# Image 1's last quad scored by single products, nine turned quads, and 25 GpSimd multiplications in image 1

**Profiler page.** One profiled execution on the slowest core, in us unless ns is written; L12 is line 12 of the kernel. 1 busy time (PEld: TensorE's weight loads), 2 busy tenths in 40 slices (PEclk: granted clock), 3 DMA queues, 4 the chain that ended last, 5 costly groups with the idle time before them and its releaser, 6 DMA issues.

```text
span 168.7 us, 2909 instructions; the slowest of 8 cores (166.3 to 168.7 us)
## 1 busy us (share of the span) xinstructions
PE 128.1 (76%) x960; PEld 70.3 (42%) x960; DVE 140.8 (83%) x272; ACT 103.0 (61%) x173; POOL 134.7 (80%) x124
## 2 busy tenths in 40 slices
PE   4296586569779999999999989399988687575700
PEld 1011010015133258488743877049565456262500
DVE  4187889969999998989987997959999998988731
ACT  3545457376258971641565697459699899896300
POOL 4757989838969996084519999859999999999991
PEclk9999999999999999999999999969999999999585
DMA  4999999999999940000000065065029287778696
GB/s 122 261 303 317 330 344 342 332 346 321 312 347 321 319 174 7 0 0 4 0 2 4 0 280 218 0 278 223 2 105 389 99 344 309 307 258 363 264 342 212
DMA packets 7430, 35.84 MB, mean 212 GB/s; under 512 B 886, under 2 KB 1911, under 8 KB 3704
## 3 DMA queue, kind: packets, MB, share of 16 engines
q1 hardware_dynamic: 7416, 35.67, 59.7%
HBM read 18.89 MB, written 16.78 MB: 211 GB/s over the span
## 4 chain that ended last, share of the span: by engine, by line
POOL 23%; PE 19%; DVE 18%; issue 15%; DMA 15%; SPq 4%; ACT 3%; POOLq 1%; DVEq 0%; ACTq 0%
DMA xs<-x 15%; POOL xs L438 7%; POOL xs L427 5%; PE bank L618 4%; POOL prods L416 4%; PE bank L683 4%; POOL prods L420 4%; PE bank L609 3%; PE bank L712 3%; DVE scores L832 3%; SPq L306 2%; PE bank L603 2%; DVE xs L1004 2%; DVE xs L987 2%; DVE scores L867 1%
## 5 line engine op out<-in xcount | busy, mean ns | idle before, releaser
L388 POOL TENSOR_TENSOR prods<-xs,wq_all 128x512 f32<-128x512 f32 x42 | 52.4, 1282 | 8.9 <-DMA xs<-x 4.8
L460 ACT ACTIVATE ring<-xs 128x1024 f32<-128x1024 f32 x32 | 32.4, 1050 | 19.1 <-DMA xs<-x 18.9
L832 DVE TENSOR_REDUCE scores<-prods 128x32 f32<-128x512 f32 (+1 forms) x48 | 39.1, 853 | 2.9 <-POOL prods L388 2.9
L438 POOL TENSOR_TENSOR xs<-xs,prods 128x512 f32<-128x512 f32 x21 | 28.1, 1354 | 0.1
L522 ACT ACTIVATE ring<-bank,wcol,ucol 128x512 f32<-128x512 f32 x32 | 24.1, 769 | 6.2 <-PE bank L755 4.0
L987 DVE SCALAR_TENSOR_TENSOR xs<-bank,gate,xs 128x512 f32<-128x512 f32 x32 | 23.2, 743 | 3.6 <-ACT gate L539 2.0
L427 POOL TENSOR_TENSOR xs<-xs,prods 128x512 f32<-128x512 f32 x15 | 20.9, 1395 | 5.5 <-ACT prods L571 5.5
L786 PE MATMUL bank<-ident,ring 128*128 128x128 f32 x128 | 20.9, 294 | 4.3 <-DVE xs L987 4.3
L603 PE MATMUL bank<-xs,ones 128*32 128x512 f32 x128 | 18.7, 658 | 6.3 <-DMA xs<-x 6.3
L967 DVE CUSTOM_DVE_ANT_0 junk<-xs,bank,wk_all 128x512 bf16<-128x512 f32 x32 | 23.0, 738 | 0.0
L609 PE MATMUL bank<-ring,ones 128*32 128x512 f32 x128 | 17.8, 630 | 6.0 <-ACT ring L460 5.9
(11 more groups left out here) (137 smaller groups left out, 167.1 us busy)
## 6 DMA issues: line engine op xcount, KB each, us to landing
xs<-x SPq DMA_DIRECT2D x15, 1024.0 KB, 20.5
out<-xs SPq DMA_DIRECT2D x14, 1024.0 KB, 4.3
out<-xs SPq DMA_DIRECT2D x8, 256.0 KB, 3.0
xs<-x SPq DMA_DIRECT2D x2, 512.0 KB, 4.9
wv<-ch_wv_w SPq DMA_DIRECT2D x1, 512.0 KB, 33.5
wz<-ch_wz_w SPq DMA_DIRECT2D x1, 512.0 KB, 30.6
wq<-sp_wq_w SPq DMA_DIRECT2D x1, 512.0 KB, 19.3
wv2t<-sp_wv_w_t SPq DMA_DIRECT2D x1, 512.0 KB, 21.3
```

The lines of the kernel that those rows point to most:

```text
L388: g.tensor_tensor(prods[:, n % 2 * QUAD + t, :], xs[:, image, q * QUAD + t, :], wq_all[:], ALU.mult).then_inc(multiplied, 1)
L438: g.tensor_tensor(dst, dst, shift_slot(n), ALU.add).then_inc(shifted, 1)
L460: s.activation(ring[:, at:at + 2, :], xs[:, image, q * QUAD + 2 * half:q * QUAD + 2 * half + 2, :], ACT.Square).then_inc(squared, 1)
L832: v.tensor_reduce(scores[:, image, first:first + step, 0:GROUPS], prods[:, at + lo:at + lo + step, :].rearrange("p t (g e) -> p t g e", e= ...
```

**Starting point.**

| what | before |
|---|---|
| time, median of three | 171.42 us |
| the profiled execution's own time | 170.4 us |
| its span | 168.7 us |
| TensorE busy | 128.1 us (76%) |
| VectorE busy | 140.8 us (83%) |
| ScalarE busy | 103.0 us (61%) |
| GpSimd busy | 134.7 us (80%) |
| GpSimd products for scoring (L388) | 42, 52.4 us |
| VectorE products for scoring (L822) | 22, 14.5 us |
| VectorE reductions of them (L832) | 48, 39.1 us |

**Reference program.**

```python
y = gn(x)                                    # 32 groups of 16 channels, per image
prob = softmax(y @ ch_wq_w + ch_wq_b)        # over the 4096 tokens: "scores", "logits"
z = layernorm((prob @ (y @ ch_wv_w + ch_wv_b)) @ ch_wz_w + ch_wz_b) * gamma + beta
c = sigmoid(z)                               # one factor for each channel
q = softmax(mean(c * y @ sp_wq_w + sp_wq_b))
s = sigmoid((c * y @ sp_wv_w + sp_wv_b) @ q)  # one factor for each token
out = x + s * c * y
```

**Modification.** The last quad of image 1 no longer has its products reduced by group. Once the deviations of image 1 are known, VectorE builds one row wq * (reciprocal deviation) for all channels in wq's PSUM bank, and for each of the quad's four tiles one multiplication with sum writes the logit directly. Seven quads of image 1 are scored as before, with 25 of their 28 tiles multiplied by GpSimd and three by VectorE. Quad 4 of image 0 goes from aaaa to cccd, quads 3 and 7 of image 1 go to aaaa: nine turned quads and seven others. The weighing and the reduction to logits in image 1 cover 28 tiles. GpSimd's direct products wait for 60 scored tiles instead of 64. All four plans are new.

```diff
--- before.py
+++ after.py
@@ -38,13 +38,15 @@
 
 
 KINDS = (
-    ("ccdd", "aaaa", "bccc", "aaaa", "aaaa", "bbcd", "aaaa", "cccd"),
-    ("aaaa", "bcdd", "aaaa", "bccd", "aaaa", "ccdd", "aaaa", "bcdd"),
+    ("ccdd", "aaaa", "bccc", "aaaa", "cccd", "bbcd", "aaaa", "cccd"),
+    ("aaaa", "bcdd", "aaaa", "aaaa", "aaaa", "ccdd", "aaaa", "aaaa"),
 )
 TURNED = [(i, q) for i in range(IMAGES) for q in range(QUADS) if KINDS[i][q] == "aaaa"]
 LAID = [(i, q) for i in range(IMAGES) for q in range(QUADS) if KINDS[i][q] != "aaaa"]
 
-POOLED = ((3, 2, 3, 2, 3, 2, 3, 2), (3, 3, 3, 2, 3, 3, 3, 2))
+POOLED = ((3, 2, 3, 2, 3, 2, 3, 2), (3, 4, 3, 4, 3, 4, 4, 0))
+
+LATE = (0, 1)
 
 ADDED = (2, 1)
 
@@ -74,22 +76,21 @@
 
 PLANS = dict(
     pe=(
-        "8L w 8L c 3L 2c 3L c L 3c L 5c 4L c 2L c t c t c 2L 2c 2t c C c 2t 2C x c x C 2t b 5C x 3C 2b t b C x t b t "
-        "C 2b C t b C t x 2C x t b C t C b t C b x b x 2t b 2t 2b t x b x t b 3t b x 2b x 2t 3b 2t b t x b x t b t 2b "
-        "2x 4b"
+        "6L w 11L c 2L 2c 3L c L 4c L 4c L c 2L c t c L c 4L 2c 2t C c 2C t c 2t c x 2t C x b 8C x b t b C b x C t C "
+        "2t C t b x 2b t b C x 2b 2C t 2b 2t C t C t x t x b x b 2t 2b x b t b t 2b 2t x 2t x b t x 2b t b x 2b 2t b "
+        "t b x t x t b t 2b x b x 4b"
     ),
     dve=(
-        "7L w 12L w 4L 2c 2L c 3L 2c 14L c 8L c 4L c 3L c L c L c L c C L C c 2L c L C 6L c C c C 7r h f C 2e r 2f r "
-        "f C r h r f m C r f C f C f 2C m e C r h r m C r f r C f C e r f r f r h r f r 2f r e r h r f r f e m f r 2f "
-        "h r f m 2f 3r f e r h r 2f e 2f e h f m f e 2f e"
+        "9L w L w 12L c L c 2L c 3L 4c 16L 2c L c 2L c 3L c L c 2L c 2L C c C 2L C 2L c 3y c 2y 3C c r C 2r h 3r C e "
+        "r f r e 2r 2f C f r m C 2r C h r C f r C f C f e f C h 2r 4f C r m 2C 2r m r h f 2r f e 2f h r 2f r 2f e r e "
+        "m h 2r f e 3f h 3f e f e h 4f h 4f"
     ),
     act=(
-        "18L c 4L 2c 3L 2w 3L w L c 3L w c 2k C 2c 3k g k 2C k n k 3n 2g n C n k 2n k g 2n k 5n k C n k 2n g 2C n k n "
-        "g k 2n k n g 3n 2k g 2k 3n g 2k g k n k 2n g 2n k n g n 2k 3n k n k 2n g k g k 2n k n g 2n g 3n"
+        "19L c 3L 2c w 3L w 2L c L w 2L w 2L c k 2c k C 4k g 2C k n k n g 4n C g k 5n 2k g k 3n C 3n k g k n C g 2n C "
+        "k 3n 2k 2n k n k g n k g 5n g n 2k g 2n 2k n 2k n g n 2k g 4n g n 2k g k n k g k n k g 2k 2g"
     ),
     pool=(
-        "20L c 20L 2c L C L 3d m 3d m 2s 2d m 2s m C s m 2s C s d m 2d m s 2d m d 2s m d s d s d m d 2s 2m 2s d 2m 2s "
-        "2d m 2s d"
+        "22L c 18L c 5L C c 8d 2m d 2s 2m d s C m 3s 2m s C s d m 2s d s 2m 2s m s m d s d s m s m 4d m 2s"
     ),
 )
 
@@ -170,6 +171,7 @@
         cols = sb("cols", [P, IMAGES, 2 * J])
         half_rs = sb("half_rs", [P, IMAGES, J])
         logits = sb("logits", [P, IMAGES, TILES])
+        score_const = sb("score_const", [P, IMAGES])
         lmax = sb("lmax", [P, IMAGES])
         neg_max = sb("neg_max", [P, IMAGES])
 
@@ -225,8 +227,9 @@
         (made, cleared, wq_spread, wq_kept, wq_summed, bias, bias_ps, wz_summed, wz_meaned, centred) = (
             sem(n) for n in ("made", "cleared", "wq_spread", "wq_kept", "wq_summed", "bias", "bias_ps", "wz_summed",
                              "wz_meaned", "centred"))
-        (squared, summed_x, summed_sq, multiplied, multiplied_v, scored) = (
-            sem(n) for n in ("squared", "summed_x", "summed_sq", "multiplied", "multiplied_v", "scored"))
+        (squared, summed_x, summed_sq, multiplied, multiplied_v, scored, score_row, scored_late) = (
+            sem(n) for n in ("squared", "summed_x", "summed_sq", "multiplied", "multiplied_v", "scored", "score_row",
+                             "scored_late"))
         (turned, kept, dotted, dots_kept, gate_ps, summed, tanhed_a, gated_a, returned, finished_a) = (
             sem(n) for n in ("turned", "kept", "dotted", "dots_kept", "gate_ps", "summed", "tanhed_a", "gated_a",
                              "returned", "finished_a"))
@@ -270,6 +273,9 @@
 
         def weights_of(tile):
             return prob[:, tile:tile + (SW - 1) * APART + 1:APART]
+
+        def early_tiles(image):
+            return TILES - QUAD * LATE[image]
 
         def shift_slot(n):
             return prods[:, n % SHIFTS, :]
@@ -376,7 +382,7 @@
             def multiply():
                 pool.wait_ge(wq_kept, 1)
                 for image in range(IMAGES):
-                    for q in range(QUADS):
+                    for q in range(QUADS - LATE[image]):
                         n = quad_no(image, q)
                         for t in range(POOLED[image][q]):
                             pool.wait_ge(loaded[image][q], 16)
@@ -409,7 +415,7 @@
             def direct():
                 for n, (image, q, t) in enumerate(DIRECT):
                     pool.wait_ge(ev["shift_row"], image + 1)
-                    pool.wait_ge(scored, TILES * IMAGES)
+                    pool.wait_ge(scored, sum(map(early_tiles, range(IMAGES))))
                     if n >= DIRECTS:
                         pool.wait_ge(finished_d, n - DIRECTS + 1)
                     dst = direct_slot(n)
@@ -759,7 +765,8 @@
 
             def dots():
 
-                pe.wait_ge(scored, TILES * IMAGES)
+                pe.wait_ge(scored, sum(map(early_tiles, range(IMAGES))))
+                pe.wait_ge(scored_late, QUAD * sum(LATE))
                 for k, (image, q) in enumerate(TURNED):
                     if k:
                         pe.wait_ge(summed, k)
@@ -812,13 +819,15 @@
                 dve.wait_ge(scores_set, 1)
                 dve.wait_ge(wq_kept, 1)
                 for image in range(IMAGES):
-                    for q in range(QUADS):
+                    for q in range(QUADS - LATE[image]):
                         n = quad_no(image, q)
                         at = n % 2 * QUAD
                         dve.wait_ge(loaded[image][q], 16)
                         if n == 0:
                             dve.wait_ge(loaded_rest, 16)
                         for t in range(POOLED[image][q], QUAD):
+                            if n > 1:
+                                dve.wait_ge(scored, QUAD * (n - 2) + t + 1)
                             v.tensor_tensor(prods[:, at + t, :], xs[:, image, q * QUAD + t, :], wq_ps[:], ALU.mult
                                             ).then_inc(multiplied_v, 1)
                             own += 1
@@ -863,18 +872,24 @@
                                        ).then_inc(ev["var"], 1)
                 yield
                 dve.wait_ge(ev["rows_ps"], image + 1)
-                dve.wait_ge(scored, TILES * (image + 1))
-                v.tensor_tensor(scores[:, image, :, :], scores[:, image, :, :],
+                tiles = slice(0, early_tiles(image))
+                dve.wait_ge(scored, sum(map(early_tiles, range(image + 1))))
+                v.tensor_tensor(scores[:, image, tiles, :], scores[:, image, tiles, :],
                                 at[:, ROWS_AT + GROUPS:ROWS_AT + 2 * GROUPS + 1].unsqueeze(1).to_broadcast(
-                                    [P, TILES, GROUPS + 1]), ALU.mult).then_inc(ev["weighed_s"], 1)
+                                    [P, early_tiles(image), GROUPS + 1]), ALU.mult).then_inc(ev["weighed_s"], 1)
 
                 v.tensor_tensor(picked[:, image, :, :],
                                 at[:, ROWS_AT:ROWS_AT + 2 * GROUPS].rearrange("p (k e) -> p k e", e=PER),
                                 member[:].unsqueeze(1).to_broadcast([P, 2 * J, PER]), ALU.mult).then_inc(ev["masked"], 1)
                 dve.wait_ge(ev["weighed_s"], image + 1)
-                v.tensor_reduce(logits[:, image, :], scores[:, image, :, :], AX.X, ALU.add).then_inc(ev["logits"], 1)
+                v.tensor_reduce(logits[:, image, tiles], scores[:, image, tiles, :], AX.X, ALU.add
+                                ).then_inc(ev["logits"], 1)
+                yield
                 dve.wait_ge(ev["logits"], image + 1)
+                if LATE[image]:
+                    dve.wait_ge(scored_late, QUAD * LATE[image])
                 v.tensor_reduce(lmax[:, image:image + 1], logits[:, image, :], AX.X, ALU.max).then_inc(ev["lmax"], 1)
+                yield
                 dve.wait_ge(ev["masked"], image + 1)
                 v.tensor_reduce(cols[:, image, :], picked[:, image, :, :], AX.X, ALU.add).then_inc(ev["cols"], 1)
                 dve.wait_ge(ev["cols"], image + 1)
@@ -955,6 +970,32 @@
                 v.tensor_scalar(key_bias[:, image:image + 1], small[:, CONST_AT:CONST_AT + 1], ainv[:], 0.5, ALU.mult,
                                 ALU.mult).then_inc(ev["key_bias"], 1)
                 yield
+
+            def score_late():
+
+                image = IMAGES - 1
+                at = early[image]
+                dve.wait_ge(ev["rows_ps"], image + 1)
+                own = sum(QUAD - n for i in range(IMAGES) for n in POOLED[i][0:QUADS - LATE[i]])
+                if own:
+                    dve.wait_ge(multiplied_v, own)
```

(19 more changed lines are left out.)

**Outcome.** New time over old: 1.0276, so slower.

The changed kernel is slower: 177.95 us in the median of its four executions against 171.38 us, and the ratio is 1.0276 with a 95% interval of 1.0205 to 1.0346. By the ratio the change costs some 4.7 us.

What follows compares the result with a forecast made beforehand. The prediction took GpSimd to bound the kernel after scoring: 8 us less finishing against 3.8 us more scoring, net 4.3 to 8.1 us, about half the middle off for other engines' waits, about 4 us left: 167.3 us, range 163.5 to 171.8 us.

Steps and rivals of the forecast that it cites:

- GpSimd bounds the finishing: After scoring: GpSimd sets the time, its four lines busy 71.4 us, 93% of 76.7 us from 92 us on.
- six operations fewer: Finishing: GpSimd's operations fall from 58 to 52, at about 1.35 us each, 8 us off.
- 3.8 us for more multiplications: Scoring: three more GpSimd multiplications at 1.28 us cost 3.8 us together, partly fitting into its waits for VectorE.
- a net 4.3 to 8.1 us: GpSimd over scoring and finishing: between 8.1 - 3.8 = 4.3 us and 8.1 us less work.
- half of the middle: Finishing: about half the middle of GpSimd's net saving goes to waits for VectorE and TensorE, leaving about 4 us.
- The rival: End of kernel: image 1's logits wait for four single products, turned quads queue on TensorE and VectorE; 173.5 us, slower 0.15.
- VectorE no longer holds GpSimd up in scoring: Scoring: VectorE drops seven multiplications and four reductions, takes four single products of about 0.74 us, and delays GpSimd less.

**Why the prediction was wrong.**

It forecast 167.3 us, 4 us faster; measured was 2.8% slower, about 176 us. **The main cause: the chain of small steps of image 1 delivers its key (the vector from which that image's token gates are computed) 5.9 us later, at 123.6 us instead of 117.7 us in the medians of eight cores, and the end of this kernel keeps its distance to that key.** From key to end it is 50.6 us before the change and 48.6 us after it, so a key that is 5.9 us late and a remainder that is 2 us shorter make about 4 us of loss.

Point by point (a quad is four tiles of 128 tokens, 1 MB; turned tiles are those that TensorE transposes for finishing and back):

- *GpSimd bounds the finishing, and six operations fewer take 8 us from it, 3.8 us for more multiplications aside.* The size was right: GpSimd's last operation came at 159.1 us instead of 164.8 us, 5.7 us sooner in spite of its later start, and from key to last finished tile it is 42.3 us instead of 48.0 us. The picture of the end was a little too strong: GpSimd's additions and multiplications were 60% of the chain of waits in the last 28.7 us before the change, beside 24% in which nothing visible was waited for.
- *Of a net 4.3 to 8.1 us, about half of the middle goes to waits of the other engines, and about 4 us are left.* Half of the middle is 3.1 us, so the 4 us forecast were already 1 us more than this rule gives. But the step that failed is the term that the sum did not have: it took the start of image 1's finishing as fixed, at no cost. The start came 5.9 us later, for two reasons.
  - *The new order.* Counted from image 0's channel gate, which is at 68.5 us before and 68.6 us after in the median, and on cores with the full clock from there on, the key comes after 48.0 us before the change (three cores) and after 52.3 us in the changed kernel with two filler matmuls more (one core): 4.3 us. Of it 2.8 us are there at the maximum of the logits. Before the change VectorE went from the last sum over image 0's key straight to the weighing, at 79.1 us on core 1:

```profile
75.86 1.87 DVE L832 TENSOR_REDUCE scores<-prods 128x32 f32<-128x512 f32 x3 [0.28 <-POOL prods L388]
77.65 0.21 DVE L944 SCALAR_TENSOR_TENSOR vcol<-bank,ainv,ucol 128x4 f32<-128x4 f32 x1
77.78 0.21 DVE L946 TENSOR_SCALAR key<-bank,ainv 128x4 f32<-128x4 f32 x1
78.13 1.02 DVE L950 CUSTOM_DVE_ANT_0 wk<-wcol,key 128x4 f32<-128x4 f32 x1
79.09 0.08 DVE L950 DVE_READ_ACCUMULATOR2_ANT wk_sum<- 128x1 f32 x1
79.09 1.24 DVE L867 TENSOR_TENSOR scores<-scores,bank 128x1056 f32<-128x1056 f32 x1
```

  After it, on core 1, which has the full clock in this stretch too, it had its sums by 75.6 us but then waited 1.3 us for the deviations, built the row of weights, and took the four single products that write the last quad's logits (L995) with image 0's key between them; the weighing (L877) starts at 82.9 us:

```profile
77.19 0.70 DVE L982 TENSOR_TENSOR bank<-wq_all,bank 128x512 f32<-128x512 f32 x1 [1.29 <-PE bank L669]
...
79.02 0.75 DVE L995 CUSTOM_DVE_ANT_0 junk<-xs,bank,score_const 128x512 bf16<-128x512 f32 x1 [0.17 <-DVE logits L995]
79.69 0.08 DVE L995 DVE_READ_ACCUMULATOR2_ANT logits<- 128x1 f32 x1
79.99 0.22 DVE L959 SCALAR_TENSOR_TENSOR vcol<-bank,ainv,ucol 128x4 f32<-128x4 f32 x1 [0.22 <-PE bank L624]
...
82.22 0.75 DVE L995 CUSTOM_DVE_ANT_0 junk<-xs,bank,score_const 128x512 bf16<-128x512 f32 x1 [0.17 <-DVE logits L995]
82.89 0.08 DVE L995 DVE_READ_ACCUMULATOR2_ANT logits<- 128x1 f32 x1
82.89 1.11 DVE L877 TENSOR_TENSOR scores<-scores,bank 128x924 f32<-128x924 f32 x1
```

  Over half of that is made good up to image 1's channel gate (24.7 us where it took 26.3 us), and 3.1 us are lost again from the gate to the key (10.8 us where it took 7.7 us). The new kinds and plans put other finishing work between the chain's steps there; which piece of it costs the time was not taken apart. With only the late scoring undone (the last quad scored by products and sums again, kinds and order as in the change) the key came after 51.2 us on two cores, the stretch from gate to key still took 10.8 us, and the medians of key and span (123.6 and 172.6 us) stayed those of the change. So the single products are 1.1 of the 4.3 us, and the new order with its kinds and shares is 3.2 us.
  - *The low clock.* On most cores TensorE's granted clock is at 0.50, which is 1.2 GHz, for 7 to 14 us from 76 us on, where the kernel before held 2.4 GHz on all eight cores from 52 to 96 us. Sixteen cores of two kernels that differ only in two filler matmuls put its price at 2.5 us: logit maximum at 87.8 us against 85.4 us. The kernel before was not free of it: five of its eight cores fell between 95 and 110 us, which made the distance from image 0's gate to the key 49.2 to 49.6 us instead of 48.0 us. In the medians of all eight cores the low clock puts 2.6 us on that distance after the change and 1.3 us before it, so it explains 1.3 us of the loss and the order the larger part.
- *The stores*, which the prediction did not count. They go out in the order of the quads. Image 0's last quad is finished 18.5 us behind image 1's key, and then nine quads of 1 MB, most of them ready, leave at 3 us each: 141.0 + 9 x 3 = 168 us on a core whose last store landed at 167.8 us. Core 1 of the kernel before had not filled its DMA engines at the end (the last two columns are their share and GB/s):

```profile
155.00:160.00 5.00, 2.40 (x12) 1.55 (x12) 3.90 (x5) 2.00 (x4) 5.00 (x5) 0.71 0.73 300
160.00:165.00 5.00, 0.00 (x0) 0.00 (x0) 1.44 (x3) 0.00 (x0) 4.64 (x4) 0.50 0.88 327
```

  After the change the share is 1.00 and 1.02 there. So 3.5 of the 5.7 us won behind the key are lost to stores. With eight GpSimd operations of image 1 cut to one column the last tile came 3.1 us sooner and the span stayed within 0.8 us, the DMA share at 1.02 to 165 us. On the time per quad: by the Trainium skill, "HBM Reference", section "Specifications (TRN2)", a core that streams alone reaches about 425 GB/s and each of two that share a memory domain about 358 GB/s. On core 1 of the changed kernel the trace has 387 GB/s from 150 to 155 us and 359 GB/s in the next 5 us, between the two figures, and then 316 GB/s at a DMA share of 1.02, which is below both.
- *The rival*: six turned quads of image 1 wait for a chain that the single products lengthen, 173.5 us. Its mechanism, a late chain with everything behind it, was the right one, and the turned tiles did become the last. It was given too little weight (0.15 for slower by over 1%) and 2.6 us too little time, and it blamed the single products, which are only 1.1 us of it; it had neither the rest of the new order, nor the low clock, nor the stores. That a later key alone makes the kernel longer by as much is shown by the late scoring put into the kernel before with its kinds kept: key 7.3 us later, key to last tile 48.0 us as before, span 7.6 us longer, ratio 1.039.
- *VectorE no longer holds GpSimd up in scoring.* GpSimd's products did end sooner (72.2 us instead of 75.8 us on core 1). But VectorE's last sum came only 2.1 us sooner, and nothing behind it could use this, since the deviations came no sooner.

What stays open: no kernel here gave the new kinds of tiles a key as early as 117.7 us, so that the change would pay with it is argued (117.7 + 48.6 = 166.3 us of span, against 168.2 us) and not shown. Which step of the new order costs the 3.1 us between gate and key was not isolated. And what sends the clock down at 76 us was not found.

**What to carry to other kernels.**

Where a serial chain releases the bulk of the work, forecast the release time first and the work behind it second: a saving on the engine that bounds the bulk is worth nothing for each microsecond by which the chain comes later. Put side by side the distance from release to end over several kernels; where it is constant, the question is only what moves the release. And once the bounding engine has been relieved by a few microseconds, look at the next thing in the queue behind it, here stores issued in a fixed order, before counting the gain.

**What the hardware showed beyond this.**

- Tiny operations of VectorE that read two tiles in SBUF can wait for GpSimd. Core 3 of the changed kernel:

```profile
56.42 0.22 DVE L913 SCALAR_TENSOR_TENSOR pool_c<-bank,inv_mass,cols 128x4 f32<-128x4 f32 x1
56.68 3.81 DVE L917 TENSOR_TENSOR pool_y<-pool_c,cols 128x4 f32<-128x4 f32 x1
```

  Four elements a partition took 3.81 us, the length of three GpSimd products of 1.27 us, on the chain of image 0, while GpSimd was busy for 4.47 of the 5 us from 56 to 61 us. On the other seven cores the same instruction took 0.31 to 1.13 us. The Trainium skill, "SBUF — State Buffer", section "SBUF: two separate sides", has VectorE and GpSimd share one pair of ports that an instruction holds for its whole length, VectorE's with two SBUF inputs among them. The trace agrees that VectorE waits, but here the wait went on over more than one GpSimd instruction.
- The granted clock of TensorE fell although it had been busy for 3.74 and 4.00 us of the two windows of 4 us before it (the changed kernel with two filler matmuls in TensorE's gap at 68 us, core 2). In the second of these windows it ran transposes, products of 256 columns, and products of one column.
- Whether a core gets the low clock differs from core to core of one execution: before 100 us it had it on seven of eight cores in the profile of the changed kernel, and on three of eight in that of the kernel that differs from it only in the order of its stores, the first of which go out behind 100 us.
